# A 516-byte table moved behind the work buffers of a graph-aggregation kernel

## The diff under test

The allocation of `consts_sb` is moved from in front of `raw` to behind `work`. No instruction, size, order or semaphore differs. `x_hi` and `x_lo` are each 64 x 128 x 4 = 32,768 bytes wide, `raw` 65,536, `a_hi` and `a_lo` 32,768 each, and `work` 8,192, so only `consts_sb` has a width that is no multiple of 128 bytes. `stats` and what follows it have the same widths in front of them as before.

```diff
         x_hi = sb("x_hi", [P, PARTS * CHUNKS, F], F32R)
         x_lo = sb("x_lo", [P, PARTS * CHUNKS, F], F32R)
-        consts_sb = sb("consts_sb", [P, P + 1])
         raw = sb("raw", [P, RAW, CHUNKS, ROWS])
         a_hi = sb("a_hi", [P, SPLIT, CHUNKS, ROWS], F32R)
         a_lo = sb("a_lo", [P, SPLIT, CHUNKS, ROWS], F32R)
 
         work = sb("work", [P, XIN, CHUNKS, F])
+        consts_sb = sb("consts_sb", [P, P + 1])
         stats = sb("stats", [P, BLOCKS, 6])
```

## The program it belongs to

```python
hidden = x * W                    # x: 8192 x 128, W: 128, adj: 8192 x 8192, all float32
y = x + adj @ hidden
out = (y - mean(y)) / sqrt(var(y) + 1e-5)      # over the last axis
```

## Baseline

| | before |
|---|---|
| time, median of 3 runs | 747.11 us (745.62 to 747.36) |
| profiled execution, its own time | 746.18 us |
| its span | 744.4 us |
| PE (matmul) busy | 729.1 us, 98% |
| PEld (weight load) busy | 584.4 us, 79% |
| DVE (VectorE) busy | 633.4 us, 85% |
| ACT (ScalarE) busy | 544.0 us, 73% |
| HBM read, written | 272.70 MB, 4.19 MB |
| mean granted TensorE clock | 0.998 |

### Profiler output for the unedited kernel

The page is one execution under the profiler, slowest core; times in us unless marked ns, Lnnn a source line. Parts: engine busy times, 40 slices in busy tenths (PEclk is TensorE's granted clock), DMA queues, the critical chain, the costliest instruction groups (busy, mean ns, idle before and its releaser), DMA issues.

```text
span 744.4 us, 7909 instructions
## 1 busy us (share of the span) xinstructions
PE 729.1 (98%) x3136; PEld 584.4 (79%) x3136; DVE 633.4 (85%) x537; ACT 544.0 (73%) x437; POOL 0.2 (0%) x4
## 2 busy tenths in 40 slices
PE   5999999999999999999999999999999999999996
PEld 3888888888888888888888888888888888888884
DVE  4888998887998989989889798887879888798894
ACT  5777777676787777787787776877767777677772
POOL 0000000000000000000000000000000000000000
PEclk9999999999999999999999999999999999999999
DMA  8999999999999999999999999999999999999940
GB/s 300 418 420 419 419 418 420 420 417 421 422 402 420 367 367 397 363 381 389 375 372 383 356 375 392 355 390 382 391 372 361 374 385 388 388 357 370 381 166 14
DMA packets 42660, 277.40 MB, mean 373 GB/s; under 512 B 4736, under 2 KB 5632, under 8 KB 9984
## 3 DMA queue, kind: packets, MB, share of 16 engines
q1 hardware_dynamic: 42624, 276.91, 94.1%
HBM read 272.70 MB, written 4.19 MB: 372 GB/s over the span
## 4 chain that ended last, share of the span: by engine, by line
PE 97%; DMA 1%; ACT 0%; SPq 0%; DVE 0%; issue 0%; ACTq 0%; DVEq 0%
PE sums L364 32%; PE sums L362 32%; PE sums L368 32%; DMA raw<-adj_l 1%; PE turned L377 1%; ACT a_hi L193 0%; SPq L160 0%; SPq L159 0%; DVE stats L276 0%; DVE work L271 0%; ACT work L210 0%; ACT work L243 0%; PE turned L399 0%; ACTq L79 0%; ACT work L214 0%
## 5 line engine op out<-in xcount | busy, mean ns | idle before, releaser
L258 DVE TENSOR_TENSOR a_lo<-raw,a_hi 128x2048 fp32r<-128x2048 f32 x255 | 576.7, 2287 | 90.8 <-ACT a_hi L193 90.1
L193 ACT ACTIVATE a_hi<-raw 128x2048 fp32r<-128x2048 f32 x255 | 485.3, 1917 | 151.2 <-PE sums L368 125.7
L362 PE MATMUL sums<-a_hi,x_hi 128*128 128x512 f32 x1020 | 404.4, 396 | 2.1 <-ACT a_hi L193 2.1
L364 PE MATMUL sums<-a_hi,x_lo 128*128 128x512 f32 x1020 | 404.5, 397 | 0.0
L368 PE MATMUL sums<-a_lo,x_hi 128*128 128x512 f32 x1020 | 279.1, 395 | 0.0
L362 PEld LDWEIGHTS sums<-a_hi,x_hi 128*128 128x128 f32 x1020 | 191.7, 188 | 48.5 <-ACT a_hi L193 2.7
L364 PEld LDWEIGHTS sums<-a_hi,x_lo 128*128 128x128 f32 x1020 | 191.9, 188 | 46.6
L368 PEld LDWEIGHTS sums<-a_lo,x_hi 128*128 128x128 f32 x1020 | 191.4, 188 | 47.0
L199 ACT ACTIVATE work<-sums,consts_sb 128x512 f32<-128x512 f32 x15 | 10.2, 680 | 29.0 <-PE sums L368 29.0
L210 ACT ACTIVATE work<-work,moments 128x128 f32<-128x128 f32 x62 | 19.7, 391 | 0.8 <-DVE nrstd L295 0.8
L214 ACT ACTIVATE work<-work,nrstd 128x128 f32<-128x128 f32 x62 | 19.8, 392 | 0.0
(11 more groups left out here) (24 smaller groups left out, 38.4 us busy)
## 6 DMA issues: line engine op xcount, KB each, us to landing
raw<-adj_l SPq DMA_DIRECT2D x255, 1024.0 KB, 7.7
work<-x_l SPq DMA_DIRECT2D x15, 256.0 KB, 17.2
out_l<-work SPq DMA_DIRECT2D x15, 256.0 KB, 7.9
raw<-adj_l SPq DMA_DIRECT2D x4, 256.0 KB, 4.6
work<-x_l SPq DMA_DIRECT2D x4, 64.0 KB, 3.4
out_l<-work SPq DMA_DIRECT2D x2, 128.0 KB, 1.7
consts_sb<-consts_l SPq DMA_DIRECT2D x1, 64.5 KB, 19.7
```

What stands on the lines that cost most here:

```text
L193: act.activation(a_hi[:, t % SPLIT], raw[:, t % RAW], ACT.Copy).then_inc(hi_made, 1)
L258: vec.tensor_tensor(a_lo[:, t % SPLIT], raw[:, t % RAW], a_hi[:, t % SPLIT].bitcast(F32), ALU.subtract).then_inc(lo_made, 1)
L362: pe.matmul(sums[:, bank], x_hi[:, k * CHUNKS + c], a_hi[:, slot, c], start=(k == 0 and c == 0), stop=False)
L364: pe.matmul(sums[:, bank], x_lo[:, k * CHUNKS + c], a_hi[:, slot, c], start=False, stop=False)
```

## A guess before measuring

The prediction took TensorE's distance between matmuls, 233 ns each and 2.80 us a tile, to bound the kernel. Its likelier sum was 747 - 0; it forecast 746 us, range 690 to 749.

## On the chip

The kernel now needs 2.6% less time.

The kernel takes 727.75 us after the change (median of 4 runs, 726.27 to 728.92) against 747.24 us before (745.62 to 747.77): a ratio of 0.9743, with a 95% interval of 0.9723 to 0.9762. The profiled execution took 728.92 us, its span is 727.1 us. It is faster by 19.5 us, and no instruction was added, removed or reordered.

What follows compares the result with a forecast made beforehand.

Steps and rivals of the forecast that it cites:

- the second: Read of a_hi and a_lo as moving operand: the case where the address move gains 0; within 0.3% had chance 0.52.
- its term of 0: TensorE's matmul pace: the 0 us taken off 747 us for moving raw, a_hi, a_lo and work.

## Afterwards

### Why the prediction was right and wrong

**The main cause.** The change made the kernel faster because it brought the weights (x_hi, x_lo) and the moving operand (a_hi, a_lo) to a distance that is a multiple of 512 bytes in SBUF; before it was 32 bytes off. At this distance a matmul of 512 columns takes 226.7 ns in place of 233.3, a tile of twelve 2.72 us in place of 2.80, and 256 tiles x 0.08 = 20.5 us, of which 19.5 are seen in the medians. That the distance decides, and not the start of a buffer at a multiple of 128, two kernels show between them: with everything moved by 32 bytes, x included, the kernel took 726.7 us, though raw, a_hi, a_lo and work stood at the old odd starts; with x moved by 32 bytes and the four buffers kept at multiples of 128, so 96 bytes off a multiple of 512 from x, it took 746.16 us.

**What limits the run: right.** The prediction said that TensorE's distance between matmuls alone sets the time. The chain of waits is 97% PE before and after. ScalarE and VectorE did not get faster from the new starts (1917 and 2286 ns a tile, before 1917 and 2287), so there was nothing for TensorE to notice.

**Where the loss sits: right.** What could matter, it said, is the read of a_hi and a_lo as moving operand. The gain hung on where that operand stands against the weights, and it was seen only where the clock column has entries of 1.00. Before and after the change five matmuls near the start take 2.13 to 2.14 us, ahead of the first entries, and in a run with the buffers 64 bytes off, whose clock column reads 0.50 there, 2.14. Against the estimate of 214 ns, half of what that run took at 0.50, a matmul had 19 ns too many before the change (233.3) and 13 after it (226.7); products in bfloat16 came within 2 (215.8).

**The step that failed.** "I hold the second for somewhat likelier: then the sum is 747 - 0." The sum takes the pace of 233 ns for one that a move of addresses cannot change. No run shows its term of 0: each matmul lost 6.7 ns, and the medians 19.5 us. The runs show that the pace depends on where the weights lie relative to the moving operand. The prediction had noted that x_hi and x_lo stay where they are, and passed over it. That they stay while a moves is the change. The width of the operands' type counts as well, beside the distance: in a kernel with a third of the products in bfloat16, weights too, those lay 216 ns apart. So of the 19 ns over the estimate, 6.7 hung on the distance, and 10.9 more were gone with 2-byte operands; which of the two operands counts no run tells.

**The chances and the range.** The larger chance, 0.52 for a time within 0.3%, and the sum, 746 us, were for no change; faster, with 0.42, is what came. The buffers moved by 544 bytes and not by 516, and an odd start by itself cost nothing (726.7 us with all of them odd). The measured 727.75 us lies inside the range of 690 to 749. The low end is 57 us under 747, or 18.6 ns for each of 3,072 matmuls, so some 215 ns a matmul. No run shows that for float32r operands: 226.7 ns is the best, and 13 ns x 3,072 = 40 us over the estimate are still there. That the range held is owed to its width.

**Who meets whom.** That the two parties are both TensorE's is shown twice. In the last tiles, with loads, ScalarE and VectorE all silent, the pace before is 2.80 us a tile and after 2.71 to 2.72. And with raw at an odd start, which the loads write and ScalarE and VectorE read, but with the distance from x to a at 0, the kernel took 728.25 us. And moving the weights by 32 bytes, with the moving operand still at multiples of 128, took the gain away again (746.16 us), so the pace hangs on where both stand; what the two reads share no run shows.

**What stays open.** Why 0 and 256 bytes are good (2.72 us a tile), 64 is partly good (2.75) and the rest is not (2.78 to 2.85), and what makes the 13 ns that a float32r product at distance 0 still takes over the estimate of 214. They don't shrink with the width of the weights: with weights half as wide a tile took 2.76 to 2.77 us at distance 0 and at 32. And the fast pace has to be reached: in a kernel whose buffer slots stood at different distances, a slot at 0 behind one at 96 bytes began at 232 ns a matmul and ended at 228. With a third of the products in bfloat16, those products lay up to 11 ns closer and the others 5 ns further apart, and the kernel took 728.96 us.

### What to carry to other kernels

Where TensorE sets the time, compare the measured distance of matmuls at the granted clocks that the profile shows: here 428 ns at 0.50 set beside 233.3 at 1.00 gave an excess of some 19 ns (an estimate), and a third of it went with the layout. Look at the distance between weights and moving operand, not only at each start; for 4-byte operands with 128 columns of weights and 512 of moving operand, a multiple of 512 bytes was as good as any that was tried; so keep small tables of odd width out of the space between them. Print the real addresses first: an allocator's rounding decides what a table of 516 bytes does (here it took 544).

### What the runs showed of the hardware that was not expected

- The distance of weights and moving operand modulo 512 sets the pace of float32r matmuls at a granted clock of 1.00: for 512 columns 226.7 ns at 0 and 256 bytes, 228.9 at 64, 233.3 at 32, 96 and 128. Near the start of the run it made no difference (some 427 ns at 32, 0 and 64 bytes; the clock column reads 0.50 there in the run at 64).
- A multiple of 128 bytes is no protection: a distance of 128 gave 747.1 us, one of 384 gave 2.79 us a tile.
- Halving the width of the weights made matmuls slower at distance 0 (2.72 to 2.76 or 2.77 us a tile).
- bfloat16 products of the same width, weights in bfloat16 too, started 216 ns apart, but the float32r products next to them were slower, 231.6 ns in place of 226.7, so that mixing the types gained nothing.
